# Ranking of the last query block and the closing norm, placed in the expert stage of a two-block transformer layer

**Trace summary.** One profiled execution on the slowest core, in us unless ns is written; L12 is line 12 of the kernel. 1 busy time (PEld: TensorE's weight loads), 2 busy tenths in 40 slices (PEclk: granted clock), 3 DMA queues, 4 the chain that ended last, 5 costly groups with the idle time before them and its releaser, 6 DMA issues.

```text
span 1581.1 us, 21021 instructions
## 1 busy us (share of the span) xinstructions
PE 1345.1 (85%) x7184; PEld 910.8 (58%) x7184; DVE 1192.2 (75%) x2637; ACT 798.9 (51%) x1390; POOL 456.4 (29%) x358
## 2 busy tenths in 40 slices
PE   3358898988988989889889888877699999999997
PEld 2235574564465466456456456444477677776775
DVE  4967878878977987887887886423767877877775
ACT  3214573573574564465465455337355455555553
POOL 4000050050041032023014005005444554554554
PEclk9569999999999999999999999888699999999999
DMA  4000000000000000000000002000000000000000
GB/s 148 3 11 15 1 14 8 8 14 8 8 14 8 8 14 1 15 14 1 15 9 7 15 6 114 15 1 7 5 1 7 8 1 7 8 1 7 8 7 7
DMA packets 14954, 22.50 MB, mean 14 GB/s; under 512 B 7040, under 2 KB 7808, under 8 KB 14208
## 3 DMA queue, kind: packets, MB, share of 16 engines
q1 hardware_dynamic: 14848, 21.16, 4.5%
HBM read 10.39 MB, written 2.10 MB: 8 GB/s over the span
## 4 chain that ended last, share of the span: by engine, by line
PE 42%; DVE 35%; issue 6%; ACT 6%; POOL 4%; DMA 4%; SPq 2%; DVEq 0%; POOLq 0%; ACTq 0%
DVE nm L795 6%; PE S L1105 5%; DVE sc_sb L778 4%; PE S L1107 4%; PE S L1106 4%; PE S L1198 4%; DVE m L776 4%; PE S L1199 3%; DVE sc_sb L764 3%; POOL h_lo L390 3%; PE V L1105 3%; DVE gu_sb L1045 3%; PE S L1228 3%; PE S L1229 2%; PE V L1106 2%
## 5 line engine op out<-in xcount | busy, mean ns | idle before, releaser
L417 POOL TENSOR_TENSOR h_lo<-hs_sb,h_hi 128x512 fp32r<-128x512 f32 x168 | 220.2, 1311 | 218.3 <-ACT h_hi L628 217.1
L495 ACT ACTIVATE scratch<-S 128x1024 f32<-128x1024 f32 (+3 forms) x256 | 174.6, 702 | 196.0 <-PE S L1229 193.1
L795 DVE TENSOR_REDUCE nm<-S 128x2 f32<-128x256 f32 (+3 forms) x256 | 200.9, 819 | 51.6 <-PE S L1199 50.1
L390 POOL TENSOR_TENSOR h_lo<-scratch,h_hi 128x512 fp32r<-128x512 f32 x128 | 165.5, 1306 | 127.7 <-ACT scratch L538 126.4
L1198 PE MATMUL S<-bad,nbig 128*128 128x384 bf16 (+3 forms) x512 | 155.6, 317 | 50.2 <-DVE nm L795 27.7
L1045 DVE TENSOR_TENSOR gu_sb<-sg_sb,S 128x512 f32<-128x512 f32 x168 | 114.8, 683 | 93.5 <-PE S L1107 55.9
L1199 PE MATMUL S<-k_g,q_m 128*128 128x384 f32 (+3 forms) x512 | 182.1, 441 | 0.0
L1229 PE MATMUL S<-q_m,k_g 128*128 128x256 f32 (+3 forms) x512 | 180.2, 430 | 0.0
L382 POOL TENSOR_TENSOR ve<-ms,rms_eps 128x4 f32<-128x4 f32 x8 | 1.6, 201 | 558.5 <-ACT aoT L523 558.5
L1228 PE MATMUL S<-badT,nbig 128*128 128x256 bf16 (+3 forms) x512 | 150.2, 309 | 13.0 <-DVE nm L795 7.5
L628 ACT CAST h_hi<-hs_sb 128x512 fp32r<-128x512 f32 x168 | 103.5, 616 | 99.5 <-DVE hs_sb L1053 95.6
(11 more groups left out here) (244 smaller groups left out, 3160.1 us busy)
## 6 DMA issues: line engine op xcount, KB each, us to landing
q_m<-q_g SPq DMA_DIRECT2D x128, 64.0 KB, 2.0
x_all<-in_x SPq DMA_DIRECT2D x8, 256.0 KB, 2.7
scratch<-in_w SPq DMA_DIRECT2D x2, 1024.0 KB, 6.1
q_m<-nmT SPq DMA_DIRECT2D x128, 2.0 KB, 1.7
out<-yout SPq DMA_DIRECT2D x8, 256.0 KB, 2.0
stage<-in_gate SPq DMA_DIRECT2D x1, 1344.0 KB, 5.7
stage<-in_up SPq DMA_DIRECT2D x1, 1344.0 KB, 8.5
stage<-in_down SPq DMA_DIRECT2D x1, 1344.0 KB, 11.3
```

Source lines behind the costliest of these rows:

```text
L390: nc.gpsimd.tensor_tensor(h_lo[:, n % HR, :], h_sb[:, n % HR, :], h_hi[:, n % HR, :].bitcast(F32), ALU.subtract).then_inc(lo_ready.sem, 1)
L417: nc.gpsimd.tensor_tensor(h2_lo[:, r, :], hs_sb[:, r, :], h2_hi[:, r, :].bitcast(F32), ALU.subtract).then_inc(lo2_ready.sem, 1)
L495: nc.scalar.activation(probs[:, e % 4, :, 0:w], S[:, 2 * p:2 * p + 2, 0:w], ACT.Exp, scale=SCALE)\
L795: nc.vector.tensor_reduce(nm[:, g, i, 2 * p:2 * p + 2], S[:, 2 * p:2 * p + 2, 0:n_i], AX.X, ALU.max, negate=True).then_inc(max_done.sem, 1)
```

**Starting point.**

- median of 3 runs: 1599.77 us (1599.47 to 1600.32)
- profiled execution: 1582.96 us, span 1581.1 us, granted clock 0.941
- TensorE matmul busy: 1345.1 us (85%)
- VectorE busy: 1192.2 us (75%)
- ScalarE busy: 798.9 us (51%)
- GpSimd busy: 456.4 us (29%)
- chain that ended last, by engine: PE 42%, DVE 35%, issue 6%, ACT 6%, POOL 4%, DMA 4%

**Reference program.**

```python
x = x + layernorm(attn_block(layernorm(x)))   # x is (8, 512, 128)
x = x + layernorm(ffn_block(layernorm(x)))

# attn_block: S = 512, D = 128, 16 heads of 8, 4 index heads of 64, TOPK = 64, 4 experts
xn = rmsnorm(x, norm1_w)
q, k, v = xn @ wq, xn @ wk, xn @ wv
idx_scores = einsum("bth,bths->bts", xn @ idx_ww,
                    relu(einsum("bthd,bsd->bths", xn @ idx_wq, xn @ idx_wk)))
idx_scores = where(causal, idx_scores, NEG)
mask = (the 64 best keys of each query) & causal
attn = softmax(where(mask, q @ k.T / sqrt(8), NEG))
x = x + (attn @ v) @ wo
xn2 = rmsnorm(x, norm2_w)
probs = softmax(xn2 @ gate_w)                 # the best 2 of 4 experts, weights normalised to 1
h = gelu(einsum("btd,edh->beth", xn2, w1) + b1)     # 512 hidden columns per expert
out = x + (sum over experts of weight * (h @ w2 + b2))

# ffn_block: 8 experts of width 336 with silu(g) * u, a router, and an actor
# that sets how many experts count for a token
```

**Change tried.** The last query block has no round in the attention stage (`FIRST` ends in 0) and all eight in the expert stage, three more than before; the scaling of the norm of batch b + 2 and the first expert's output stand between them. Its mask is transposed by itself at step 11, those of the other blocks at step 7 (all were at step 6), all into bank `M0`. `tail_stats` and `tail_out` of batch b - 1 stand in the expert stage of b, the power that belongs to them stands ahead of the twelfth `h_lo` on GpSimd, and `x2` has two copies. The hidden activations have three slots in place of four. At the start the low parts of the expert weights are made by VectorE in place of GpSimd, the front of batch 1 stands between the rounds of batch 0's last block, and batch 0's masks are transposed inside the first batch's attention stage. Left out below are the lines that only write `HR1` for `HR` or `x2[:, b % 2]` for `x2`.

```diff
@@ -55,7 +55,9 @@
 C_RW, C_AW1, C_AB1, C_AW2, C_AB2, C_DESC = 0, 8, 136, 137, 143, 149
 N_SMALL2 = C_DESC + MAX_K
 HR = 4
-LAG1, NORM_AT, WT_AT, MASK_AT = 3, 2, 2, 6
+LAG1, NORM_AT, WT_AT = 3, 2, 2
+HR1 = LAG1
+MASK_AT, LAST_MASK_AT, TAIL1_AT = 7, 11, 11
 
 LAG = 3
 TAIL_AT = LAG
@@ -189,7 +191,7 @@
         vex = sb("vex", [P, 2 * NT])
         rsx = sb("rsx", [P, 2 * NT])
         x1 = sb("x1", [P, NT, D])
-        x2 = sb("x2", [P, NT, D])
+        x2 = sb("x2", [P, 2, NT, D])
         xm = sb("xm", [P, NT, D])
         k_g = sb("k_g", [P, G, T], F32R)
         q_g = sb("q_g", [P, G, T], F32R)
...
@@ -376,26 +378,22 @@
                 nc.gpsimd.tensor_tensor(dst[:, 0:w], src[:, 0:w], mhalf[:, 0:w], ALU.pow).then_inc(done.sem, 1)
 
             def body(b, tail, ahead, front):
-                if tail:
-                    power(rs, ve, NT, var1_ready, var1_ready.at(b - 1, 1), rstd1_ready)
                 pool.wait_ge(ms_ready.sem, ms_ready.at(b, 1))
                 nc.gpsimd.tensor_tensor(ve[:, :], ms[:, :], rms_eps[:, :], ALU.add).then_inc(pool_step.sem, 1)
                 power(rs, ve, NT, pool_step, pool_step.at(b, 1), rms_ready)
                 for n in range(N1):
                     if front and n == NORM_AT:
                         power(rsx, vex, 2 * NT, var_ready, var_ready.at(b + 2, 1), rstd_ready)
+                    if tail and n == TAIL1_AT:
+                        power(rs, ve, NT, var1_ready, var1_ready.at(b - 1, 1), rstd1_ready)
                     pool.wait_ge(h_ready.sem, h_ready.at(b, n + 1))
-                    if n >= HR:
-                        pool.wait_ge(down_done.sem, down_done.at(b, n - HR + 1))
-                    nc.gpsimd.tensor_tensor(h_lo[:, n % HR, :], h_sb[:, n % HR, :], h_hi[:, n % HR, :].bitcast(F32),
+                    if n >= HR1:
+                        pool.wait_ge(down_done.sem, down_done.at(b, n - HR1 + 1))
+                    nc.gpsimd.tensor_tensor(h_lo[:, n % HR1, :], h_sb[:, n % HR1, :], h_hi[:, n % HR1, :].bitcast(F32),
                                             ALU.subtract).then_inc(lo_ready.sem, 1)
 
             power(rsx, vex, 2 * NT, var_ready, 1, rstd_ready)
             power(rsx, vex, 2 * NT, var_ready, 2, rstd_ready)
-            for n, (_, cols, hi, lo) in enumerate(SPLIT1[1:], 1):
-                pool.wait_ge(weights_hi.sem, n + 2)
-                nc.gpsimd.tensor_tensor(lo, stage1[:, n % 2, 0:cols], hi.bitcast(F32), ALU.subtract)\
-                    .then_inc(moe_weights_lo.sem, 1)
             body(0, False, True, True)
             for b in range(1, NB - 2):
                 body(b, True, True, True)
@@ -472,10 +470,10 @@
                 act.wait_ge(v_ps.sem, v_ps.at(b, 1))
                 nc.scalar.copy(v_aug[:, :, :, 0:DH], M1.rearrange("p (i h d) -> p i h d", i=NT, h=H)).then_inc(v_ready.sem, 1)
 
-            def masks_in(b):
-                for i in range(NT):
+            def masks_in(b, blocks):
+                for i in blocks:
                     act.wait_ge(badT_ps.sem, badT_ps.at(b, max(i, 2) + 1))
-                    src = (M, V)[i // 3][:, 1, :].bitcast(BF16)
+                    src = M0b
                     c = P * (i * (i + 1) // 2) if i < 3 else 0
                     nc.scalar.copy(badT[:, 0:i + 1, P * i:P * i + P],
                                    src[:, c:c + P * (i + 1)].rearrange("p (j n) -> p j n", n=P)).then_inc(badT_ready.sem, 1)
...
@@ -548,7 +546,9 @@
                         act.wait_ge(se_ps.sem, se_ps.at(b, e + 1))
                         nc.scalar.copy(se_sb[:, e, :], M0).then_inc(se_ready.sem, 1)
                     if ahead and n == MASK_AT + LAG1:
-                        masks_in(b + 1)
+                        masks_in(b + 1, range(NT - 1))
+                    if ahead and n == LAST_MASK_AT + LAG1:
+                        masks_in(b + 1, [NT - 1])
                     if front and n == N1 - 2:
                         parts(b + 2, 0)
                         parts(b + 2, 1)
@@ -569,10 +569,10 @@
             values_in(0)
             for n in range(NSPLIT - 2, NSPLIT):
                 parts(0, n)
-            masks_in(0)
             for n in range(HI):
                 parts(1, n)
             index_keys(1)
+            masks_in(0, range(NT))
             body(0, False, True, True)
             for b in range(1, NB - 2):
                 body(b, True, True, True)
@@ -749,7 +749,7 @@
                 nc.vector.tensor_tensor(kb[0:DI, :], V[0:DI, 1, :], ka[0:DI, :].bitcast(F32), ALU.subtract).then_inc(kb_ready.sem, 1)
 
 
-            FIRST = [TOPK // 16] * (NT - 1) + [TOPK // 16 - 1]
+            FIRST = [TOPK // 16] * (NT - 1) + [0]
 
             def rank_keys(b, i):
                 n_i = P * (i + 1)
@@ -819,20 +819,20 @@
 
             def add_experts(b):
                 dve.wait_ge(ff_ps.sem, ff_ps.at(b, 1))
-                nc.vector.tensor_tensor(x2[:, :, :], x2[:, :, :], tiles(M0), ALU.add).then_inc(ff_added.sem, 1)
+                nc.vector.tensor_tensor(x2[:, b % 2, :, :], x2[:, b % 2, :, :], tiles(M0), ALU.add).then_inc(ff_added.sem, 1)
 
             def tail_stats(b):
                 dve.wait_ge(ff_added.sem, ff_added.at(b, 1))
-                variances(x2, stats, mv)
+                variances(x2[:, b % 2, :, :], stats, mv)
                 nc.vector.tensor_scalar(ve[:, :], mv[:, :, 1], LN_EPS, None, ALU.add).then_inc(var1_ready.sem, 1)
 
             def tail_out(b):
                 dve.wait_ge(rstd1_ready.sem, rstd1_ready.at(b, 1))
                 for i in range(NT):
-                    st.add(nc.vector.tensor_scalar(x2[:, i, :], x2[:, i, :], mv[:, i, 0:1], rs[:, i:i + 1],
+                    st.add(nc.vector.tensor_scalar(x2[:, b % 2, i, :], x2[:, b % 2, i, :], mv[:, i, 0:1], rs[:, i:i + 1],
                                                    ALU.subtract, ALU.mult))
                 st.done()
-                nc.vector.tensor_tensor(x_all[:, b, :, :], x_all[:, b, :, :], x2[:, :, :], ALU.add).then_inc(xmid_done.sem, 1)
+                nc.vector.tensor_tensor(x_all[:, b, :, :], x_all[:, b, :, :], x2[:, b % 2, :, :], ALU.add).then_inc(xmid_done.sem, 1)
 
             def body(b, tail, ahead, front):
                 row_max(b, 0, [0])
@@ -845,17 +845,13 @@
                 for g in range(G):
                     if ahead:
                         rank_keys(b + 1, g)
-                    if tail and g == 0:
-                        tail_stats(b - 1)
                     if ahead and g < G - 1:
                         pick(b + 1, g)
-                    if tail and g == 0:
-                        tail_out(b - 1)
                     normalise(b, g)
                     if g + 2 < G:
                         row_max(b, g + 2)
                 dve.wait_ge(att_ps.sem, att_ps.at(b, 1))
-                nc.vector.tensor_tensor(x2[:, :, :], x1[:, :, :], tiles(M0), ALU.add).then_inc(x2_ready.sem, 1)
+                nc.vector.tensor_tensor(x2[:, b % 2, :, :], x1[:, :, :], tiles(M0), ALU.add).then_inc(x2_ready.sem, 1)
                 if ahead:
                     dve.wait_ge(x2_ready.sem, x2_ready.at(b, 1))
                     first_norm(b + 1)
...
@@ -901,10 +897,16 @@
                     rounds(sc_sb[:, :], 2)
                     for n in range(HI + G + 2, NSPLIT):
                         assemble(b + 1, n)
-                    pick(b + 1, NT - 1, 2)
+                    rounds(sc_sb[:, :], 1)
                 if front:
                     norm_apply(b + 2)
+                if ahead:
+                    rounds(sc_sb[:, :], 2)
                 expert_out(b, 0)
+                if ahead:
+                    pick(b + 1, NT - 1, 5)
+                if tail:
+                    tail_stats(b - 1)
                 if front:
                     norm_split(b + 2)
                 expert_out(b, 1)
@@ -913,6 +915,8 @@
                     assemble(b + 2, 0)
                     assemble(b + 2, 1)
                 expert_out(b, 2)
+                if tail:
+                    tail_out(b - 1)
                 if front:
                     assemble(b + 2, 2)
                     assemble(b + 2, 3)
@@ -923,23 +927,43 @@
                 norm_stats(b)
                 norm_apply(b)
 
-            def front(b):
-                norm_split(b)
-                index_weights(b)
-                for n in range(HI):
-                    assemble(b, n)
-                index_keys(b)
+            def moe_weights_low(n):
+                _, cols, hi, lo = SPLIT1[n]
+                dve.wait_ge(weights_hi.sem, n + 2)
+                nc.vector.tensor_tensor(lo, stage1[:, n % 2, 0:cols], hi.bitcast(F32), ALU.subtract)\
+                  .then_inc(moe_weights_lo.sem, 1)
 
             norm(0)
             first_norm(0)
-            front(0)
-            norm(1)
-            for i in range(NT):
+            norm_split(0)
+            moe_weights_low(1)
+            index_weights(0)
+            for n in range(HI):
+                assemble(0, n)
+            index_keys(0)
```

(72 more changed lines are left out.)

**Outcome.** The kernel now needs 0.92% more time.

The changed kernel took 1610.05 us (median of 7 runs, 1605.9 to 1613.85) and the kernel before 1597.74 us on the same occasions (7 runs, 1590.88 to 1600.32). The ratio is 1.0092, with a 95% interval of 1.0068 to 1.0115: slower by about 12.3 us.

A forecast was written before the change was run, and what follows sets the result against it. In the expert stage TensorE, with no idle time, was to stall on GpSimd's low part: about +19 us, less 0.6 us in seven batches, +15; the start gains 3 to 4 us; hence 1611 us, range 1596 to 1622.

The forecast's parts named there:

- The end of the attention stage: End of attention stage: three ranking rounds (4.4 us) leave VectorE, only about 0.6 us won; taking the closing norm away gives nothing.
- GpSimd's wait: Expert stage: the norm's power waits for late statistics, delaying GpSimd's twelfth low part; near 3 us of TensorE stall.
- The norm's output: Expert stage: the closing norm's output, 1.8 us on VectorE ahead of the last expert output, adds about 1 us.
- the two halves: Expert stage: late statistics through GpSimd plus norm's output, some 3.5 us more in each of five batches, 2 for the seventh.
- The start: Before batch 0's first maximum: batch 1 work moves between ranking rounds, but VectorE waits between rounds; gain 3 to 4 us.
- its case for the other side: Start wins 10 us of the 17 between mask and first maximum, GpSimd's wait hides behind TensorE's lead: 1588 us; faster 0.18.

**Why the prediction held, and where its terms were off.**

The forecast was 1611 us, slower, within 1596 to 1622; measured were 1610.05 us, 12.3 us above the kernel before. The sign and its cause were right. That the number came within 1 us is luck: two terms of the sum, one of either sign, were far too small, and they cancelled.

**The main cause.** The closing norm of the batch before is what makes the kernel slower. With the norm alone put back beside the first head group, and every other part of the change kept, the kernel took 1572.8 us where the kernel before took 1590.4 us and the changed one 1607.6 us. The last two are from different chips, where the kernel before differed by 0.5 us. So the rest of the change is worth 18 us, and the norm's place costs about 34 us (give or take 8, from the intervals of the two ratios). It costs by making TensorE wait, for GpSimd's low part behind the late statistics (1.9 us in a batch) and for VectorE's work behind the norm's output (1.3 and 0.7 us), and by the stretches at the lower clock that come with it. Moved alone into the kernel before, the norm cost 21 us (1611.9 against 1590.4 us).

**The end of the attention stage: right.** The prediction said that only 0.6 us of the 4.4 us of ranking taken from VectorE would be won, since TensorE's last transposes end just ahead. After the change VectorE waits 3.88 us for TensorE there; with the norm put back a batch whose clock was undisturbed took 123.4 us, against 123.8 us before. It also said that nothing is won there by the norm's leaving. From TensorE's wait for the last expert output to the next `x2`, at equal clock, it took 77.7 us with the whole norm in the attention stage, 77.8 us with its output gone from there and 77.5 us with its statistics gone and its output left, so this held to within 0.2 us.

**GpSimd's wait: right in kind, too large.** The prediction said that the power of the norm on GpSimd would wait for VectorE's late statistics, hold up the twelfth of the 16 low parts behind it, and stall TensorE by near 3 us. With only the statistics and the power in the expert stage, GpSimd waited 2.03 us and TensorE 1.88 us, and the period at equal clock rose from 123.4 to 125.3 us. The statistics ended 34.1 us after `x2`, and the forecast had them at 35.7 us; 1.0 of these 1.6 us is the scaling ahead of them, which took 2.0 us and not the 3.04 us of its old place.

**The norm's output: right in kind, too small.** It was put at 1.8 us on VectorE and 1 us in the period. It took 2.09 + 0.69 us, and the first part had taken 1.11 us in the attention stage, row of the kernel before:

```profile
507.95 1.11 DVE L832 TENSOR_SCALAR x<-x,mv,rs 128x128 f32<-128x128 f32 x4
```

With only the output in the expert stage TensorE waited 1.27 us for the projection behind it and 0.70 us for the last expert output (0.51 us in the kernel before), and the period rose from 123.4 to 125.2 us. What sets the duration is GpSimd, and not the stage. In the eight profiles these four scalings took 1.11 us wherever GpSimd was idle, 2.08 to 2.21 us where they overlapped one of its operations by 1.23 to 1.36 us, and 2.92 to 3.14 us where they overlapped two by 2.3 to 2.8 us. In the kernel with only the statistics moved, one such output stands at the end of the last expert stage, with GpSimd idle, and it took 1.11 us there:

```profile
1104.67 1.11 DVE L832 TENSOR_SCALAR x<-x,mv,rs 128x128 f32<-128x128 f32 x4
```

The Trainium skill, page "SBUF — State Buffer", section "Who interferes with whom", says that VectorE operations such as `tensor_scalar` can enter a mode in which they and GpSimd take turns for a whole instruction at a port pair. These durations agree with that.

**The step that was missing: the clock.** The prediction put 3.5 us on the two halves in each batch (its own terms, 2.8 and 1 us, add to 3.8), and they make 1.95 + 1.85 = 3.8 us at equal clock. Yet the periods of batches 1 to 5 grew by 6.2 us. The forecast counted waits at full clock and had no term for the clock. With TensorE's gaps there come more stretches at 1.2 GHz: in a mean period of these batches it was at the low clock for 15.0 us, against 6.1 us before. What shows that the gaps have a part in this is a kernel that keeps the change and fills two of them in each batch with eight unused products: 1598.3 us against 1607.6 us on the same chip, at a granted clock of 0.938 against 0.930. Where its clock stayed up, its period was 127.2 us, which is the 123.4 us plus the two halves. Of the 34 us of the norm's place, some 22 us are waits (5 x 3.8 us, and 3.4 us for the seventh batch, 123.8 against 120.4 us, though the clock was not equal there). The other 12 us fit the clock, by an estimate: in the filled kernel 13.6 us more at the low clock made a period 4.9 us longer, 0.36 us for each, and a granted clock of 0.930 and not 0.942 (the kernel with the norm put back) over 1600 us is 38 us more at the low clock, so near 14 us. The filling gave back 9.3 us. The Trainium skill, page "TensorE: Matmul & The Clock Gate", section "A second HAM failure mode: psum-queue depth-cycling", tells of a kernel whose small repeated idle times made the clock go back and forth. The 9.3 us that came back when waits of 1.3 and 0.7 us were filled agree with that; batches 2 to 5 of the kernel with only the output moved, in which just these waits stood open and the clock stayed up, show that it does not follow from them alone.

**The start: too small.** It was put at 3 to 4 us and was worth 11.3 us (first `x2` at 176.36 and not at 187.68 us). The prediction reckoned that VectorE would wait for TensorE between the ranking rounds. In fact, between the last mask and the first maximum of the kernel before VectorE had waited 10.9 us in seven pieces (3.66 us the longest), and after the change five waits of 5.1 us are left in the stretch of the last block. The first round of that block also began 2.6 us earlier (77.87 and not 80.49 us). This term was read from the two traces; no run had the start alone, but the first `x2` stood at 187.20 us with the norm alone moved and at 176.19 us with the norm alone put back. The prediction named a start that wins 10 us in its case for the other side, and that part of the case came true.

**The sum.** Forecast were +19 us in the expert stage, -4 us in the attention stage and -3.5 us at the start. What was found is +34 us for the norm's place, and -18 us for all else, of which the start is 11.3 us and the end of the attention stage about 3 us (0.4 to 0.5 us in seven batches). The 3 us that are left lie within the interval of the measurement, 6 us to either side. The two terms add to 16 us, as on the chip of the later runs (1607.63 against 1590.91 us); the first measurement had 12.3 us, and the two ratios, 1.0092 and 1.0096, lie each within the other's interval.

**What to carry to other kernels.**

Work put into an engine's idle time is free only where nobody waits for what stands behind it. Ranking rounds in VectorE's gap were free here, and 1.4 us of statistics and 2.8 us of output in the same stage cost about 34 us over the run, since a low part in GpSimd's fixed order and the next batch's projections stood behind them. A new wait of TensorE is to be priced twice, once for its length (3.8 us in a batch here) and once for the stretch at the lower clock that can follow it (some 12 us over the run). The best kernel was the change with its closing norm left where it was, 1572.8 us.

**What the runs showed of the hardware that was not expected.**

- Eight unused products in TensorE's gaps in each of five batches made a kernel faster by 9.3 us (1607.6 to 1598.3 us). In one batch TensorE busy for 2.00 of 4 us was followed by 4 us at a granted clock of 0.50, and with the gap filled, busy for 3.88 of 4 us, by 4 us at 1.00.
- The falls do not follow each gap. With only the norm's output moved, TensorE was busy for 2.00 of 4 us in batch 2 as well, and the next 4 us ran at 1.00. In the profile of the filled kernel, batches 2 and 4 had 3.4 us at the low clock and batches 1, 3 and 5 had 17.0 us, with the same wait of 1.91 us for GpSimd in them. What picks the batch was not found.
- The same four scalings of 128 x 128 on VectorE took 1.11 us with GpSimd idle, 2.08 to 2.21 us beside one subtraction of 128 x 512 on GpSimd and 2.92 to 3.14 us beside two.
